# Two transformer layers with iterated attention inverse: keys and values of the two end batches projected ahead of the queries

**Profiler page.** One profiled execution on the slowest core, in us unless ns is written; L12 is line 12 of the kernel. 1 busy time (PEld: TensorE's weight loads), 2 busy tenths in 40 slices (PEclk: granted clock), 3 DMA queues, 4 the chain that ended last, 5 costly groups with the idle time before them and its releaser, 6 DMA issues.

```text
span 1098.4 us, 30597 instructions
## 1 busy us (share of the span) xinstructions
PE 1072.9 (98%) x11070; PEld 1014.5 (92%) x11070; DVE 806.0 (73%) x2401; ACT 691.3 (63%) x2148; POOL 345.2 (31%) x523
## 2 busy tenths in 40 slices
PE   7999999999999999999999999999999999999896
PEld 6999999899999989999998999999899998999685
DVE  3466678687877868788787777868777786876674
ACT  3757494774938567493856749486583947647433
POOL 3212332432433243242423323242332324313332
PEclk9999999999999999999999999999999999999998
DMA  4000000000000000000000000000000000000000
GB/s 158 8 4 10 21 13 21 14 21 12 20 2 10 19 13 19 12 10 13 10 19 13 19 6 7 21 10 19 13 19 5 8 25 5 19 9 21 4 4 3
DMA packets 31916, 18.15 MB, mean 17 GB/s; under 512 B 6016, under 2 KB 31616, under 8 KB 31744
## 3 DMA queue, kind: packets, MB, share of 16 engines
q1 hardware_dynamic: 31872, 17.56, 5.6%
HBM read 16.38 MB, written 1.17 MB: 16 GB/s over the span
## 4 chain that ended last, share of the span: by engine, by line
PE 94%; DVE 3%; ACT 1%; POOL 1%; issue 0%; DMA 0%; POOLq 0%; DVEq 0%; ACTq 0%
PE core_bank L602 27%; PE core_bank L604 26%; PE layer_bank L614 7%; PE pre_bank L678 5%; PE layer_bank L868 3%; PE layer_bank L855 3%; PE layer_bank L756 3%; PE layer_bank L743 3%; PE layer_bank L837 3%; PE layer_bank L764 2%; PE pre_bank L654 2%; PE layer_bank L643 2%; PE pre_bank L824 1%; ACT A L940 1%; PE core_bank L901 1%
## 5 line engine op out<-in xcount | busy, mean ns | idle before, releaser
L604 PE MATMUL core_bank<-F,EE 128*128 128x128 f32 x2560 | 338.5, 276 | 0.6 <-DVE F L1055 0.6
L604 PEld LDWEIGHTS core_bank<-F,EE 128*128 128x128 f32 x2560 | 312.7, 192 | 1.7 <-DVE F L1055 0.8
L602 PE MATMUL core_bank<-E_work 128*128 128x128 f32 x2048 | 272.6, 278 | 0.0
L602 PEld LDWEIGHTS core_bank<-E_work 128*128 128x128 f32 x2048 | 248.8, 192 | 14.7 <-issue 14.3
L930 ACT ACTIVATE EE<-core_bank 128x512 f32<-128x512 f32 x320 | 192.5, 618 | 51.0 <-PE core_bank L602 48.0
L1055 DVE SCALAR_TENSOR_TENSOR F<-E_work,core_bank 128x512 f32<-128x512 f32 x256 | 171.3, 675 | 70.3 <-ACT EE L930 68.3
L934 ACT ACTIVATE E_work<-core_bank 128x512 f32<-128x512 f32 x256 | 153.0, 616 | 21.4 <-PE core_bank L604 19.3
L934 ACT ACTIVATE E_last<-core_bank 128x512 f32<-128x512 f32 x64 | 38.2, 597 | 130.3 <-PE core_bank L604 130.1
L1377 POOL TENSOR_TENSOR A<-A,rinv 128x512 f32<-128x512 f32 x64 | 65.9, 1040 | 157.1 <-DVE rinv L1084 157.1
L940 ACT ACTIVATE P<-S,negmax 128x128 f32<-128x128 f32 x240 | 92.7, 391 | 4.8 <-DVE negmax L1296 4.8
L1111 DVE SCALAR_TENSOR_TENSOR E_first<-pre_bank,neg_scale,packed 128x128 f32<-128x128 f32 x244 | 71.4, 345 | 18.0 <-PE pre_bank L678 16.1
(11 more groups left out here) (267 smaller groups left out, 2140.0 us busy)
## 6 DMA issues: line engine op xcount, KB each, us to landing
combine_spread<-combine_dram SPq DMA_DIRECT2D x30, 256.0 KB, 3.8
packed<-weights_dram SPq DMA_DIRECT2D x1, 3577.0 KB, 11.9
x_pre<-x_dram SPq DMA_DIRECT2D x16, 64.0 KB, 1.8
ctxT_pre<-ctxT_dram SPq DMA_DIRECT2D x16, 64.0 KB, 1.8
x_post<-x_dram SPq DMA_DIRECT2D x16, 64.0 KB, 1.8
ctxT_post<-ctxT_dram SPq DMA_DIRECT2D x15, 64.0 KB, 1.8
combine_dram<-combineT SPq DMA_DIRECT2D x60, 2.0 KB, 1.4
out_dram<-x SPq DMA_DIRECT2D x15, 64.0 KB, 1.6
```

The costliest lines, as they stand in the source:

```text
L602: last = mm(out, src[:, hd, :], src[:, hd, :], start=True, stop=True)
L604: last = mm(out, EE[:, hd, :], F[:, hd, :], start=True, stop=True)
```

**Starting point.**

- median of three runs: 1100.2 us (1099.97 to 1100.48)
- profiled execution, its own time: 1100.16 us
- its span: 1098.4 us
- TensorE (PE) busy: 1072.9 us, 98%
- VectorE (DVE) busy: 806.0 us, 73%
- ScalarE (ACT) busy: 691.3 us, 63%
- GpSimd (POOL) busy: 345.2 us, 31%
- granted TensorE clock, mean: 0.994
- chain that ended last: PE 94%, DVE 3%, ACT 1%, POOL 1%

**Task.**

```python
def _L0_xattn_ref(queries, keys, values, Wq, bq, Wk, bk, Wv, bv, Wo, bo, n_heads, n_landmarks):
    ...
    q = (queries @ Wq + bq).reshape(B, L, H, -1).transpose(0, 2, 1, 3)
    k = (keys @ Wk + bk).reshape(B, L, H, -1).transpose(0, 2, 1, 3)
    v = (values @ Wv + bv).reshape(B, L, H, -1).transpose(0, 2, 1, 3)
    D = q.shape[-1]
    Q_l = q.reshape(B, H, M, L // M, D).mean(axis=-2)
    K_l = k.reshape(B, H, M, L // M, D).mean(axis=-2)
    kernel_1 = jax.nn.softmax(jnp.einsum('bhld,bhmd->bhlm', q, K_l), axis=-1)
    kernel_2 = jax.nn.softmax(jnp.einsum('bhnd,bhmd->bhnm', Q_l, K_l), axis=-1)
    kernel_3 = jax.nn.softmax(jnp.einsum('bhmd,bhld->bhml', Q_l, k), axis=-1)
    X = kernel_1 @ _iterative_inv(kernel_2) @ (kernel_3 @ v)
    ...

def _L1_xattn_ref(query, key, value, mask, Wq, bq, Wk, bk, Wv, bv, Wo, bo):
    ...
    q = proj(query, Wq, bq)
    k = proj(key, Wk, bk)
    v = proj(value, Wv, bv)
    scores = jnp.einsum('bhqd,bhkd->bhqk', q, k) / jnp.sqrt(jnp.float32(D_K))
    scores = jnp.where(mask[:, None, :, :], scores, NEG_INF)
    attn = jax.nn.softmax(scores, axis=-1)
    x = jnp.einsum('bhqk,bhkd->bhqd', attn, v)
    ...

x = x + _L0_xattn_ref(_layernorm(x, axis=-1), ctx_1024, ctx_1024, ..., 16, 128)
x = x + _L0_ffn_ref(_layernorm(x, axis=-1), ...)          # 16 experts, 4 chosen, shared expert
x = x + _L1_xattn_ref(_layernorm(x, axis=-1), ctx_1024, ctx_1024, mask_BxSxS2_bf1, ...)   # 16 heads of 8
x = x + _L1_ffn_ref(_layernorm(x, axis=-1), ...)          # 8 experts, 2 chosen, shared expert
return x
```

**Modification.** In the opening batch's first layer and the final batch's second layer, the projections of keys and values are functions of their own, which wait for weights and context but not for the normalised input. They write banks of the core stage, which is not running then. Values are added to their bias, and keys copied and masked, from those banks; the query is projected and copied by itself, and the scores wait for the masked keys and the query copy. At the start the context is loaded ahead of the first weights. At the end, keys and values are issued before the final batch's first layer is through. The fill of the last score tile is issued earlier on GpSimd. The order tables of the head and of the last batches are new throughout; those of the repeated body are unchanged. In the last batches a pulse stands at nearly every step from 195 to 236. The diff is cut: left out are declarations of semaphores and the order lines of the other batches' stages.

```diff
--- before.py
+++ after.py
         HEAD_PE_AT = {
             "before": {
-                "before.x_T": (70,), "before.qkv": (83,), "before.scores": (83,), "before.A_T": (117, 118, 125, 135,),
-                "before.gram": (166, 218, 219, 235, 237, 238,), "before.colsum_T": (209,), "before.scale": (220,),
+                "before.x_T": (23,), "before.qkv": (35,), "before.scores": (61,), "before.A_T": (113, 176, 193, 201,),
+                "before.gram": (214, 235, 236, 237, 238, 239,), "before.colsum_T": (234,), "before.scale": (237,),
+                "before.kv": (18,),
             },
             "warm": {
                
-                "warm.pulse": (30, 46, 48, 50, 52, 58, 84, 88, 100, 102, 106, 107, 108, 116, 117, 119, 120, 124, 152, 153, 154, 222, 223, 224,),
+                "warm.pulse": (0, 7, 10, 11, 13, 14, 41, 42, 62, 91, 92, 93, 104, 105, 112, 124, 158, 162, 163, 183, 185, 197, 205, 206,),
             },
         }
...
             "before": {
-                "before.x_T": (199,), "before.q_k": (199,), "before.exp": (203, 229, 231, 237,),
-                "before.A_T": (233, 237, 238, 239,),
+                "before.x_T": (184,), "before.q_k": (215,), "before.exp": (225, 226, 228, 237,),
+                "before.A_T": (236, 237, 238, 239,), "before.k": (126,),
             },
         }
...
         LAST_PE_AT = {
...
             "second1": {
-                "second.x_T": (105,), "second.qkv": (120,), "second.scores": (134,),
-                "second.P_T": (186, 188, 189, 190,), "second.P_v": (191,), "second.out": (191,),
-                "second.xn_T": (197,), "second.logits": (197,), "second.up": (197, 198, 199,),
-                "second.down": (199, 200, 208,),
+                "second.x_T": (110,), "second.qkv": (121,), "second.scores": (152,),
+                "second.P_T": (177, 178, 187, 188,), "second.P_v": (189,), "second.out": (192,),
+                "second.xn_T": (196,), "second.logits": (196,), "second.up": (196, 197, 198,),
+                "second.down": (202, 220, 221,),
             },
...
             "second2": {
-                "second.x_T": (200,), "second.qkv": (201,), "second.scores": (209,),
-                "second.P_T": (222, 223, 224, 225,), "second.P_v": (225,), "second.out": (227,),
-                "second.xn_T": (234,), "second.logits": (234,), "second.up": (234, 235, 236,),
-                "second.down": (237, 238, 239,),
+                "second.x_T": (205,), "second.qkv": (205,), "second.scores": (206,),
+                "second.P_T": (222, 226, 229, 231,), "second.P_v": (233,), "second.out": (235,),
+                "second.xn_T": (235,), "second.logits": (235,), "second.up": (235, 236, 237,),
+                "second.down": (237, 238, 239,), "second.kv": (99,),
             },
             "warm": {
                
-                "warm.pulse": (87, 97, 146, 162, 173, 174, 177, 179, 181, 183, 186, 187, 188, 189, 190, 192, 193, 194, 195, 199, 200, 201, 202, 203, 204, 205, 206, 207, 208, 209, 210, 211, 212, 213, 214, 215, 216, 217, 218, 219, 220, 221, 222, 223, 224, 225, 226, 227, 228, 229, 230, 231, 232, 233, 234, 235, 236, 238, 239,),
+                "warm.pulse": (81, 146, 165, 169, 170, 171, 172, 181, 182, 183, 185, 186, 187, 189, 190, 192, 193, 195, 196, 197, 198, 199, 200, 201, 202, 203, 204, 205, 206, 207, 208, 209, 210, 211, 212, 213, 214, 215, 216, 217, 218, 219, 220, 221, 222, 223, 224, 225, 226, 227, 228, 229, 230, 231, 232, 233, 234, 235, 236,),
             },
...
             "second2": {
-                "second.x_T": (230,), "second.k": (231,), "second.exp": (231, 232, 233, 234,),
-                "second.P_T": (234, 235, 236, 237,), "second.P_v": (237,), "second.xn_T": (237,),
+                "second.x_T": (229,), "second.k": (110,), "second.exp": (229, 230, 231, 232,),
+                "second.P_T": (232, 235, 236, 237,), "second.P_v": (237,), "second.xn_T": (237,),
                 "second.gate_exp": (237,), "second.relu": (237, 238, 239,),
             },
...
             "second1": {
-                "second.norm_stats": (110,), "second.q_v": (116,), "second.copy": (125, 129, 136, 175,),
-                "second.max": (129, 167, 175, 176,), "second.inverse_sum": (179, 181, 182, 185,), "second.x3": (201,),
-                "second.logits": (215,), "second.gate": (217,), "second.hidden": (217, 219, 220,),
-                "second.weigh": (224, 225,), "second.sum": (226,), "second.x4": (226,),
+                "second.norm_stats": (113,), "second.q_v": (119,), "second.copy": (146, 149, 158, 168,),
...
             "second2": {
-                "second.norm_stats": (222,), "second.q_v": (225,), "second.copy": (227, 229, 230, 231,),
-                "second.max": (229, 230, 231, 232,), "second.inverse_sum": (233, 234, 235, 236,), "second.x3": (236,),
+                "second.norm_stats": (223,), "second.q_v": (223,), "second.copy": (226, 228, 230, 231,),
+                "second.max": (228, 230, 231, 232,), "second.inverse_sum": (232, 233, 234, 235,), "second.x3": (236,),
                 "second.logits": (236,), "second.gate": (236,), "second.hidden": (236, 237, 238,),
-                "second.weigh": (238, 239,), "second.sum": (239,), "second.x4": (239,),
+                "second.weigh": (238, 239,), "second.sum": (239,), "second.x4": (239,), "second.v": (115,),
             },
         }
...
         LAST_POOL_AT = {
...
             "second2": {
-                "second.fill": (234,), "second.root_bo": (235,), "second.mask_k": (236,),
+                "second.fill": (231,), "second.root_bo": (236,), "second.mask_k": (230,),
                 "second.normalise": (236, 237, 238, 239,), "second.root3": (239,),
             },
         }
...
@@ -510,10 +513,10 @@
             def load_before(p):
                 wait_prior(sp, pre_xn_ready, p)
                 sp.dma_start(x_pre[:], x_d[p]).then_inc(x_pre_loaded, 16)
+                wait_prior(sp, qkv0_ready, p)
+                sp.dma_start(ctxT_pre[:], ctxT_d[p]).then_inc(ctx_pre_loaded, 16)
                 if isinstance(p, int) and p == 0:
                     sp.dma_start(W[:, 0:FIRST], w_d[:, 0:FIRST]).then_inc(first_loaded, 16)
-                wait_prior(sp, qkv0_ready, p)
-                sp.dma_start(ctxT_pre[:], ctxT_d[p]).then_inc(ctx_pre_loaded, 16)
...
+            def project_kv0_first():
+                pe.wait_ge(first_loaded, 16)
+                pe.wait_ge(ctx_pre_loaded, 16)
+                mm(core_bank[0][:, 0:P], field("wk0"), ctxT_pre[:], start=True, stop=True)
+                mm(core_bank[1][:, 0:P], ctxT_pre[:], field("wv0"), start=True, stop=True).then_inc(qkv0_ready, 1)
+
+            def project_q0_first():
+                pe.wait_ge(pre_T_copied, 1)
+                mm(core_bank[2][:, 0:P], field("wq0"), xT_pre[:], start=True, stop=True).then_inc(q0_first_ready, 1)
+
...
-            def scores0(p):
+            def scores0(p, first):
 
                 pe.wait_ge(k0_masked, p + 1)
+                if first:
+                    pe.wait_ge(q0k0_copied, p + 1)
                 wait_prior(pe, scores1_copied, GROUPS * (p - 3) + GROUPS)
...
             def before(p, h, at, first):
                 if h in at["before.x_T"]:
                     transpose_x(p, first)
+                if first and h in at["before.kv"]:
+                    project_kv0_first()
                 if h in at["before.qkv"]:
-                    project_qkv0(p)
+                    if first:
+                        project_q0_first()
+                    else:
+                        project_qkv0(p)
                 if h in at["before.scores"]:
-                    scores0(p)
+                    scores0(p, first)
                 if h in at["before.A_T"]:
...
             def up_linear(p, i, last):
                 if not last:
                     pe.wait_ge(swish_ready, 3 * p + i + 1)
+                elif i == 0:
+                    pe.wait_ge(k_end_copied, 1)
                 a = AT["w3"][0] + BANK * i
                 for k in range(GROUP):
                     made = mm(finish_bank(i, last)[:, P * k:P * (k + 1)], W[:, a + P * k:a + P * (k + 1)], xnT[0][:], start=True, stop=True)
...
+            def project_kv1_end():
+                m = second_layer[1]
+                pe.wait_ge(end_loaded, 32)
+                pe.wait_ge(E_copied, STEPS * GROUPS * B)
+                mm(core_bank[0][:, 0:P], m.ctxT[:], field("wv1"), start=True, stop=True)
+                mm(core_bank[0][:, P:2 * P], field("wk1"), m.ctxT[:], start=True, stop=True).then_inc(kv_end_ready, 1)
+
             def project_qkv1(p, end):
                 m = second_layer[end]
                 pe.wait_ge(post_T_copied, p + 1)
                 out = second_bank(end)
+                if end:
+                    mm(out[:, 0:P], field("wq1"), m.x2T[:], start=True, stop=True).then_inc(qkv1_ready, 1)
+                    return
                 mm(out[:, 0:P], field("wq1"), m.x2T[:], start=True, stop=True)
```

(113 more changed lines are left out.)

33 lines of the change are left out of this document (16 added, 17 removed).

**Effect.** About level: a run takes 0.44% less time than it did.

The changed kernel takes 1095.5 us (median of six runs, 1094.4 to 1097.3) against 1100.2 us before: 4.7 us less, ratio 0.9956 with a 95% interval of 0.9943 to 0.9969. The profiled execution took 1095.59 us, with a span of 1093.8 us.

A forecast was written before the change was run, and what follows sets the result against it. TensorE is busy for 98% of the span and the repeated body untouched, so only the two ends can give time: 1.3 us in the opening plus 2.1 at the end, sum 3.4, gives 1096.8 us, range 1094.8 to 1099.2.

The forecast's parts named there:

- The opening, said to save 1.3 us: Opening batch: keys and values projected early, key copy and mask beside the input's transposition and projection; 1.3 us saved.
- the query path left in series: Opening: only the query path stays in series, gaining the two projections ahead of it, 0.43 us each.
- The 9.83 us named as the start of the scores: Opening before the change: scores start at 9.83 us, after projections, copies and mask one behind the other.
- The query's copy was to end at 8.4 us: Opening after the change: end of the query copy put at about 8.4 us, giving the 1.3 us saved.
- the weights were to land 0.45 us later: Opening: weights land some 0.45 us later, since the context load is issued first.
- The loop passes the opening's gain on: Opening: all of the head, and so the first squaring, hangs on the 1.3 us saved; the repeated body is untouched.
- The end, said to save 2.1 us: Last scores: only the query copy (0.3) is left behind the projection, which ends 0.45 us sooner; 2.1 us saved.
- such a cost only as a danger: Last batches: as part of the slower case, the redrawn middle costs another, toward 1101.5 us.
- The delayed weighings and the sum of the batch before in idle time: Behind the last scores: two weighings and one sum of 1.9 us move into idle time of VectorE.
- TensorE's rate, left out of the sum: Last batches: granted clock had a mean of 0.66; more real work before the probabilities' turning should keep it up.
- both of the last two: Slower case: pulses delay turned groups at half clock by 2 us; last up and down products cost 2 us more.
- The missing pulse before the last norm's transposition: End: no pulse is left between the output projection and the last norm's transposition; no size of its own.

The follow-up runs named there:

- the opening's part alone: Head, its functions and load order as in the changed kernel, last batches as in the kernel before: 1099.1 us against 1099.8, ratio 0.9996.
- the end's part alone: Changed kernel with the opening's orders, functions and load order as in the kernel before: 1095.4 us against 1099.8, ratio 0.9967.

**Why the forecast held, and what its sum left out.**

The main cause of the gain is that keys and values are projected, copied and masked before the late input is ready, in two chains that nothing else overlaps. In the opening batch and in the final batch's second layer these steps stood in one line with the query's; now they run ahead of them or beside them. With only the final batch's keys and values put back behind its query, all other orders new, its scores began 6.39 us after their input instead of 4.30; the time was 1098.9 us instead of 1095.5. In the opening the new code started the scores at 8.45 us instead of 9.88 and the first squaring at 28.23 instead of 29.66, both at half rate of TensorE (1.2 GHz). At full rate they started at 7.65 and 26.47 us, against 9.09 and 27.93 in the old code with more pulses in its opening. That is 2.1 and 1.4 us. With the idle stretches of both kernels filled with pulses (small matmuls on an unused tile), so that TensorE's clock stays at 1.00 of 2.4 GHz through the last batches, the changed kernel took 1092.8 and the old one 1096.1 us. These 3.2 us are close to the 3.5 of the two chains less 0.2 that the redrawn orders cost.

Point by point:

- **The opening, said to save 1.3 us, with the query path left in series.** The size fits: 1.43 us at half rate and 1.46 at full. (The 9.83 us named as the start of the scores is the end of the mask; the scores started at 9.88.) The chain was as forecast at half rate, through the query's projection. At full rate it went through the mask of the keys (ready at 7.58 us), with the query's copy ready at 7.51. That the size fits is in part luck. The query's copy was to end at 8.4 us. With the opening's part alone it ended at 8.07, and two pulses that the new order puts behind the query projection held the scores back to 8.45. One part of the sum was mis-sized: the weights were to land 0.45 us later. The first product that needs them started at 4.96, 5.11, 5.21, 5.46 and 5.58 us in five profiled executions with the new load order, against 5.03 for the first operation after the pulses before.
- **The loop passes the opening's gain on.** It did in the traces: 3.19 us at the first squaring and 3.15 at the store of batch 13, the last batch but two.
- **The end, said to save 2.1 us.** From the query projection to the scores 0.98 us instead of 3.10: that is the 2.1, and the kernel that puts keys and values back gives it again. From input to scores it went from 7.02 to 4.30 us, 2.7 us. The other 0.6 is a redrawn order: the norm's statistics start 0.40 us after the input instead of 1.01, since the squares of the batch before were made earlier.
- **What the redrawn orders cost.** Two pulses and one up product now stand ahead of the first layer's down products. From the gate logits of the batch before to the first of these it takes 2.79 us instead of 2.11. With the idle stretches filled, the final batch's input to its second layer comes 0.8 us later against the store of batch 13. With the 0.6 of above the orders come to +0.2. The forecast named such a cost only as a danger. A single unfilled execution need not show it: with keys and values put back, the same 2.79 us stand there and the input comes 0.2 us earlier than in the kernel before. Half-rate stretches of TensorE lie ahead of it in both, and not at the same steps.
- **The delayed weighings and the sum of the batch before in idle time.** They cost nothing: from the scores to the residual sum 14.29 us in the kernel before and 14.28 in the changed kernel, both filled.
- **TensorE's rate, left out of the sum.** This is the step that missed, by 1.3 us in the two executions profiled. The opening ran at full rate in one and at half rate in the other, which accounts for the 1.76 us by which the same opening code differs between two kernels. The turned probabilities went from half rate to full, 0.46 us. The last products went from 3.9 us at half rate to 6.6, which cost 0.96. The forecast had feared both of the last two; only the second came, and at 1.0 instead of 2 us.
- **The missing pulse before the last norm's transposition.** It was named as the danger for the last products. It is not enough to bring it: the same 2.7 us without a pulse were followed by half rate in the changed kernel (14.18 us to the last store) and by full rate with keys and values put back (12.66). With the stretch filled it was full rate as well (12.66).

The rate of the opening was not a property of the change. The same instructions behind the same six pulses ran at half rate in the kernel that has only the opening's part and in the one with keys and values put back at the end, and at full rate in the changed kernel (first squaring at 28.23, 28.88 and 26.47 us). With two more pulses ahead they ran at half rate again. The Trainium skill, page "TensorE: Matmul & The Clock Gate", section "What's actually happening", says that the window behind TensorE's clock gate is free-running and does not start anew with a kernel. That fits these traces, and they do not prove it, since the weights also landed at different times in them.

What stays open: by their medians the opening's part alone gave 0.7 us (ratio 0.9996, an interval that holds 1), the end's part alone 4.4 us, and both together 4.7. The traces of single executions give 1.5, 1.8 and 4.6. The runs do not show why the end's part alone was mostly faster than in the execution that was profiled; that its half-rate stretches fell otherwise in those is likely, but no trace of them exists. Of the 4.7 us the filled pair shows 3.2 as the change's own. The rest goes with where the half-rate stretches fall, and the runs do not show what decides that. The 3.2 us rests on five and four executions, whose intervals do not overlap. The pair is at one rate in the last batches only: in the one profiled execution of the changed kernel filled, the opening ran at half rate all the same.

**What to carry to other kernels.**

At the two ends of a pipelined kernel, list what the last chain holds that does not depend on its late input, and project, copy and mask it where the engines idle; the worth is the sum of the rows taken out (here 1.4 and 2.1 us), less what the redrawn order puts ahead of the chain elsewhere. When a gain of a few microseconds stands beside half-rate stretches of TensorE, fill the idle stretches of both kernels and compare that pair before crediting the change. A pulse belongs into a wait of known length and not ahead of a product that the chain needs: two of them held the opening's scores back from about 8.1 to 8.45 us at half rate.

**What the runs showed of the hardware.**

- A mean granted clock of 0.994 over the span hides the stretches that matter: in the kernel before, the last batches had stretches of 7.6, 3.7 and 3.9 us with a mean of 0.56 to 0.60, so mostly at 1.2 GHz. Filling the idle stretches took 4.1 us off it (1100.2 to 1096.1) without a change of its work; in the profiled executions 1.7 us of that lie before the first squaring and 2.5 behind the store of batch 13.
- In the opening the granted clock reads 1.00 while a pair of passes takes 0.44 us, twice the 0.22 of the loop. Here the durations tell the rate, the column does not:

```profile
5.00:12.00 7.00, 4.22 (x16) 1.00 1.02 433
```

  (kernel before, length, busy PE, granted clock, DMA share, GB/s), in which the passes of the scores products took 1.22 to 1.23 and 1.06 us, instead of 0.70 and 0.59 to 0.61 in the changed kernel's profiled execution, where the column reads 1.00 as well.
- The same 2.7 us without work on TensorE were followed by a granted clock of 0.50 for 6.6 us in one kernel and by 1.00 in another with the same instructions around them. So the length of the idle stretch alone did not tell the rate that followed.
- Removing all six opening pulses from the changed kernel left its median where it was (1095.6 us on one chip, 1095.5 with them on another).
